# Two expert layers around an attention layer: one list of rows by pairs of experts in place of two lists by single experts

**Profile.** The page is one execution under the profiler, slowest core; times in us unless marked ns, Lnnn a source line. Parts: engine busy times, 40 slices in busy tenths (PEclk is TensorE's granted clock), DMA queues, the critical chain, the costliest instruction groups (busy, mean ns, idle before and its releaser), DMA issues. The chain is left out here.

```text
span 1549.2 us, 47378 instructions
## 1 busy us (share of the span) xinstructions
PE 1322.2 (85%) x17084; PEld 1188.1 (77%) x17084; DVE 1096.6 (71%) x2928; ACT 880.0 (57%) x1836; POOL 887.3 (57%) x1579
## 2 busy tenths in 40 slices
PE   7758888898468999999999999999997639988985
PEld 7648887788357888888888888888886538878885
DVE  7775563556277888999898998989986466553554
ACT  4434661555146777776676776776764236533562
POOL 3562565255635666667766676766767424561556
PEclk9878998999679999999999999999999769999997
DMA  8436863774101212223222232232222657646661
GB/s 251 166 111 195 272 225 138 257 241 157 54 17 30 48 45 50 55 59 81 64 64 70 63 79 65 63 84 56 71 59 55 199 160 248 232 174 241 200 226 69
DMA packets 218578, 193.42 MB, mean 125 GB/s; under 512 B 105189, under 2 KB 182251, under 8 KB 218353
## 3 DMA queue, kind: packets, MB, share of 16 engines
q1 hardware_dynamic: 184800, 114.06, 27.1%
q0 software_dynamic: 24576, 67.94, 11.9%
q10 hardware_dynamic: 8976, 8.40, 1.8%
HBM read 102.63 MB, written 94.01 MB: 127 GB/s over the span
## 5 line engine op out<-in xcount | busy, mean ns | idle before, releaser
L1737 DVE SCALAR_TENSOR_TENSOR raw_w<-attn_raw,taps,raw_w 128x256 f32<-128x256 f32 x576 | 239.8, 484 | 4.5 <-ACT raw_w L2146 4.4
L525 PE MATMUL ffn_both<-ws,ffn_xhi 128*128 x1152 | 204.2, 288 | 7.3 <-DVE ffn_xlo L743 3.8
L525 PEld LDWEIGHTS ffn_both<-ws,ffn_xhi 128*128 128x128 f32 x1152 | 163.2, 189 | 16.7 <-issue 16.6
L2424 POOL TENSOR_TENSOR attn_inv<-attn_inv,attn_term 64x14 f32<-64x14 f32 (+6 forms) x448 | 134.4, 300 | 35.1
L1337 PE MATMUL attn_fr<-attn_xhi,wqkv 128*128 128x256 f32 x768 | 140.1, 291 | 4.0 <-ACT attn_bth L2153 2.3
L2421 POOL TENSOR_TENSOR attn_term<-attn_small,attn_inv 64x14 f32<-64x14 f32 (+6 forms) x448 | 123.0, 275 | 32.6
L548 PE MATMUL ffn_yb<-ws,ffn_hhi 128*128 x576 | 125.6, 301 | 9.3 <-ACT ffn_hhi L875 3.1
L2463 POOL TENSOR_TENSOR attn_factors<-attn_squared,attn_powers 128x10 f32<-128x10 f32 x28 | 55.2, 1970 | 130.4 <-DVE attn_squared L1835 130.4
L743 DVE TENSOR_TENSOR ffn_xlo<-ffn_both,ffn_xhi 128x1024 fp32r<-128x1024 f32 x72 | 88.1, 1223 | 55.5 <-ACT ffn_xhi L865 31.3
L870 ACT ACTIVATE ffn_sil<-ffn_both 128x512 f32<-128x512 f32 x72 | 43.1, 598 | 144.1 <-PE ffn_both L525 121.0
L748 DVE TENSOR_TENSOR ffn_hid<-ffn_both,ffn_sil 128x512 f32<-128x512 f32 x72 | 49.7, 690 | 100.8 <-ACT ffn_sil L870 98.3
(11 more groups left out here) (342 smaller groups left out, 3867.4 us busy)
## 6 DMA issues: line engine op xcount, KB each, us to landing
ffn_xb<-second_rows SPq DMA_DIRECT2D x48, 259.0 KB
ffn_more_rows<-second_rows SPq DMA_DIRECT2D x48, 259.0 KB
raw_w<-second_rows SPq DMA_DIRECT2D x40, 259.0 KB
ffn_more_rows<-first_rows SPq DMA_DIRECT2D x64, 131.0 KB, 2.1
attn_xin<-x_after_first ACTq DMA_DIRECT2D x32, 256.0 KB, 2.7
attn_xres<-x_after_first SPq DMA_DIRECT2D x32, 256.0 KB
x_after_attention<-attn_xres SPq DMA_DIRECT2D x32, 256.0 KB
attn_xg<-x_after_attention SPq DMA_DIRECT2D x32, 256.0 KB, 3.4
```

The lines of the kernel that those rows point to most:

```text
L525: last = pe.matmul(hp[:, j, :], (xhi, xlo)[b][:, k % 2, q, j * P:(j + 1) * P], ws[:, bass.ds(experts[j], 1), a, q].rearrange("p o d -> p ( ...
L1737: dve.scalar_tensor_tensor(acc[:, j, r], raw[:, j, r, :, tap:tap + P], taps[:, j, r, tap:tap + 1], acc[:, j, r], ALU.mult, ALU.add)\
L2424: pool.tensor_tensor(v[:, j + 1:, 0:j], v[:, j + 1:, 0:j], term[:, 0:k, 0:j], ALU.subtract)\
```

**Starting point.**

| what | value |
|---|---|
| time, median of 3 | 1555.35 us (1553.88 to 1556.32) |
| the profiled execution: its time, its span | 1551.01 us, 1549.2 us |
| TensorE busy | 1322.2 us (85%) |
| VectorE busy | 1096.6 us (71%) |
| ScalarE, GpSimd busy | 880.0 and 887.3 us (57% each) |
| DMA | 193.42 MB, mean 125 GB/s |
| 0 to 111 us (first gate): VectorE busy, DMA share | 81.74 us, 0.54 |
| 111 to 121 us (first table): VectorE busy | 9.90 us |
| 236 to 253 us (between the halves): TensorE, ScalarE busy | 13.05, 3.79 us |
| scaling of 128x256 rows, ScalarE (L855), one | 589 ns |
| tap product of 128x256 with a factor for each partition, ScalarE (L2146), one | 501 ns |
| silu of 128x512, ScalarE (L870), one | 598 ns |
| product of 128x256 with a factor for each partition, VectorE (L1737), one | 484 ns |
| subtraction of 128x512 hidden parts, VectorE (L753), one | 683 ns |
| an indirect store, GpSimd (L936), one | 994 ns |

**Reference program.**

```python
def ffn_ref(x, gate_w, w1, w2, w3):            # 8192 tokens x 256, 8 experts, 128 hidden
    logits = xf @ gate_w
    scores = softmax(logits, axis=-1)
    top_scores, top_idx = top_k(scores, 2)
    scale = zeros((T, E)).at[arange(T)[:, None], top_idx].set(top_scores)
    xs = scale.T[:, :, None] * xf[None, :, :]
    h = silu(einsum('etd,edh->eth', xs, w1)) * einsum('etd,edh->eth', xs, w3)
    y = einsum('eth,ehd->etd', h, w2)
    return y.sum(axis=0)

x = x + 0.5 * ffn_ref(layernorm(x), gate_w, w1, w2, w3)
x = x + attention_ref(layernorm(x), ...)       # gated delta rule, 4 heads, chunks of 64
x = x + 0.5 * ffn_ref(layernorm(x), gate_w, w1, w2, w3)
```

**Modification.** Rows are listed once, by the pair of a token's two experts (28 pairs). A step takes 2 tiles of 128 rows (TS = 2) and puts each through both experts, so that a layer has (64 + 28) / 2 = 46 steps of 2 tiles in place of 36 steps of 4. The scores are applied inside silu and inside the hidden product. The low and high halves share nothing between two passes any more: the second list, its fills and the wait between the halves are gone. The products for w1 and w3 have two sets of PSUM buffers, and the order on TensorE is up(k), turn_rows(k+2), turn_hidden(k-1), down(k-2). GpSimd issues a step's two stores after the results alone. A list's partly filled tile starts earlier and rows already done are sent out of bounds; 128 rows of padding before each list are written during the gate.

```diff
+PAIRS = E * (E - 1) // 2
+TS = 2
+NTP = NT + PAIRS
+NST = NTP // TS
...
-                for k in range(start, end):
-                    now = table_row(k, 0, mybir.EngineType.PE, E - 1)
-                    up(k, now, k == start)
-                    if k + 2 < end:
-                        turn_rows(k + 2)
-                    if k > start:
-                        down(k - 1, of)
-                    turn_hidden(k)
-                    of = now
-                down(end - 1, of)
+            for k in range(NST):
+                experts.append(registers(2 * TS * k, 2 * TS * (k + 1), mybir.EngineType.PE, E - 1))
+                up(k, experts[k])
+                if k + 2 < NST:
+                    turn_rows(k + 2)
+                if k >= 1:
+                    turn_hidden(k - 1)
+                if k >= 2:
+                    down(k - 2, experts[k - 2])
...
             def hidden(k):
-                dve.wait_ge(sil_ready, k + 1)
                 wait(dve, hT_done, k - 1)
-                dve.tensor_tensor(hid[:, k % 2], hp[:, :, HF:], sil[:], ALU.mult).then_inc(hid_ready, 1)
+                for j in range(TS):
+                    dve.wait_ge(sil_ready, TS * k + j + 1)
+                    for e in range(2):
+                        last = dve.scalar_tensor_tensor(hid[:, k % 2, j, e], hp[k % 2][:, j, e, HF:],
+                                                        xw[k % NW][:, j, DM + 3 + e:DM + 4 + e], sil[:, j, e],
+                                                        ALU.mult, ALU.mult)
+                last.then_inc(hid_ready, 1)
...
             def silu(k):
                 act.wait_ge(up_done, k + 1)
                 wait(act, hid_ready, k)
-                act.activation(sil[:], hp[:, :, 0:HF], ACT.Silu).then_inc(sil_ready, 1)
+                for j in range(TS):
+                    for e in range(2):
+                        last = act.activation(sil[:, j, e], hp[k % 2][:, j, e, 0:HF], ACT.Silu,
+                                              scale=xw[k % NW][:, j, DM + 3 + e:DM + 4 + e])
+                    last.then_inc(sil_ready, 1)
...
-            def put(k, end):
+            def put(k):
                 pool.wait_ge(to_ready, k + 1)
-                for j in range(TPB):
-                    if j % 2 == 0:
-                        pool.wait_ge(y_ready, 2 * k + j // 2 + 1)
-                        if k + 2 < end:
-                            pool.wait_ge(up_done if j == 0 else hT_done, k + 3)
+                pool.wait_ge(y_ready, k + 1)
+                for j in range(TS):
                     pool.indirect_dma_start(
-                        out=rows2 if k < NSP else sums,
...
+                        out=sums, out_offset=bass.IndirectOffsetOnAxis(ap=to[:, k % NW, j:j + 1], axis=0),
...
             def choose(m):
...
-                dve.tensor_tensor(choice[:, 1], ranked[:], over(rank2[:]), ALU.is_equal).then_inc(pick, 1)
+                dve.tensor_tensor(code[:], rank1, rank2, ALU.add).then_inc(pick, 1)
                 dve.wait_ge(pick, n + 11)
...
+                dve.tensor_tensor(choice, codes[:].unsqueeze(1).broadcast_to([P, GB, PAIRS]), over(code[:], PAIRS),
+                                  ALU.is_equal).then_inc(pick, 1)
```

More of the change, by code:

```diff
@@ L18 @@
 NG = NT // GB
[L21 to L30, removed]
+PAIRS = E * (E - 1) // 2
+TS = 2
+NTP = NT + PAIRS
+NST = NTP // TS
+REGION = B * L + P
+ROW = DM + 5
+NROWS = PAIRS * REGION
+LEAD = 16
+GROUPS = [sum(E - 1 - b for b in range(a)) for a in range(E - 1)]
 EPS = 1e-5
@@ L115, in __init__ @@
[L115 to L134, removed]
@@ L136, in zeros @@
-    def zeros(self, dve, cleared):
[L137 to L146, removed]
+        self.first_row = sb("first_row", [P, PAIRS])
@@ new lines, in __init__ @@
+        self.tile_no = sb("tile_no", [P, 1])
+        self.tile_row = sb("tile_row", [P, 1])
+        self.pad = sb("pad", [P, ROW])
+        self.count = sb("count", [P, PAIRS])
+        self.count_i = sb("count_i", [P, PAIRS], I32)
+        self.tiles = [sb(f"tiles{n}", [P, LEAD + PAIRS]) for n in range(6)]
+        self.past = sb("past", [P, PAIRS + 1])
+        self.change = sb("change", [P, 4, PAIRS + 1])
+        self.changed = sb("changed", [P, 4, PAIRS + 1])
+        self.record = sb("record", [P, 4])
@@ new lines, in __init__, with constants, small @@
+        self.start = sb("start", [P, 1])
+        self.again = sb("again", [P, 1])
+        self.spread = sb("spread", [P, P])
+        self.late = sb("late", [P, P])
+    MADE = 22
+    def constants(self, pool, made, done):
+        def small(t, base, step, by_row):
+            pool.iota(t, [[step, t.shape[1]]], base=base, channel_multiplier=by_row,
+                      allow_small_or_imprecise_dtypes=True).then_inc(made, 1)
+        small(self.first_row[:], P, REGION, 0)
+        small(self.tile_no[:], 0, 1, 1)
+        small(self.tile_row[:], 0, 1, P)
+        pool.memset(self.pad[:, 0:DM], 0.0).then_inc(made, 1)
+        pool.memset(self.pad[:, DM + 1:], 0.0).then_inc(made, 1)
+        small(self.pad[:, DM:DM + 1], B * L, 1, 1)
+        pool.memset(self.change[:, 0], 0.0).then_inc(made, 1)
+        pool.memset(self.change[:, 1], 1.0).then_inc(made, 1)
+        pool.memset(self.change[:, 2], float(P)).then_inc(made, 1)
+        pool.wait_ge(made, done + 9)
+        pool.memset(self.change[:, 1, PAIRS:], 0.0).then_inc(made, 1)
+        for a in range(1, E - 1):
+            g = GROUPS[a]
+            pool.memset(self.change[:, 0, g:g + 1], 1.0).then_inc(made, 1)
+            pool.memset(self.change[:, 1, g:g + 1], float(a + 1 - (E - 1))).then_inc(made, 1)
@@ L147, in work_out @@
+    def zeros(self, dve, cleared):
+        for buf in self.tiles:
+            dve.memset(buf[:, 0:LEAD], 0.0).then_inc(cleared, 1)
+    def work_out(self, dve, ends, ident, step, recorded):
+        count, count_i, tiles, change, record = self.count, self.count_i, self.tiles, self.change, self.record
+        n = PAIRS + 1
+        dve.tensor_tensor(count[:], ends[:, 1:n], self.first_row[:], ALU.subtract).then_inc(step, 1)
         dve.wait_ge(step, 1)
@@ L150, in work_out @@
         dve.tensor_scalar(count_i[:], count_i[:], 7, None, ALU.arith_shift_right).then_inc(step, 1)
+        dve.tensor_tensor(change[:, 3], ends[:, 1:n + 1], ends[:, 0:n], ALU.subtract).then_inc(step, 1)
         dve.wait_ge(step, 3)
-        dve.tensor_copy(ntile[:, :, E:], count_i[:]).then_inc(step, 1)
-        dve.wait_ge(step, 4)
-        dve.tensor_scalar(skip[:], ntile[:, :, E:2 * E - 1], -float(P), float(REGION), ALU.mult, ALU.add)\
+        dve.tensor_copy(tiles[0][:, LEAD:], count_i[:]).then_inc(step, 1)
@@ L155, in work_out @@
+        dve.wait_ge(step, 5)
+        dve.tensor_scalar(change[:, 2, 1:], tiles[0][:, LEAD:], -float(P), float(REGION), ALU.mult, ALU.add)\
            .then_inc(step, 1)
[L156 to L167, removed]
+        for i in range(5):
+            if i > 0:
+                dve.wait_ge(step, 6 + i)
+            dve.tensor_tensor(tiles[i + 1][:, LEAD:], tiles[i][:, LEAD:], tiles[i][:, LEAD - (1 << i):LEAD + PAIRS - (1 << i)],
+                              ALU.add).then_inc(step, 1)
@@ L168, in work_out @@
         dve.wait_ge(step, 11)
-        dve.tensor_reduce(rows[:], skipped, AX.X, ALU.add).then_inc(step, 1)
-        dve.tensor_copy(tab[:, 0, :], expert[:].rearrange("p r t -> p (r t)")).then_inc(ready, 1)
+        dve.tensor_tensor(self.past[:], self.tile_no[:].broadcast_to([P, n]), tiles[5][:, LEAD - 1:], ALU.is_ge)\
+           .then_inc(step, 1)
         dve.wait_ge(step, 12)
-        dve.scalar_tensor_tensor(last_row[:], ntile[:, :, 2 * E - 1], float(P), self.first_row[:, :, E - 1],
-                                 ALU.mult, ALU.add).then_inc(step, 1)
@@ L174, in work_out @@
-        dve.tensor_tensor(rows[:], self.tile_row[:], rows[:], ALU.add).then_inc(step, 1)
+        dve.tensor_tensor(self.changed[:], change[:], self.past[:].unsqueeze(1).broadcast_to([P, 4, n]), ALU.mult)\
+           .then_inc(step, 1)
+        dve.wait_ge(step, 13)
+        dve.tensor_reduce(record[:], self.changed[:], AX.X, ALU.add).then_inc(step, 1)
         dve.wait_ge(step, 14)
-        dve.tensor_tensor(tab[:, 1, :].rearrange("p (r t) -> p r t", r=2), rows[:],
-                          last_row[:].unsqueeze(2).broadcast_to([P, 2, NTP]), ALU.min).then_inc(ready, 1)
@@ L179, in fill_ends @@
[L179 to L189, removed]
+        dve.tensor_tensor(self.start[:], record[:, 2:3], self.tile_row[:], ALU.add).then_inc(step, 1)
@@ new lines, in work_out, with turn @@
+        dve.wait_ge(step, 15)
+        dve.scalar_tensor_tensor(record[:, 2:3], record[:, 3:4], -float(P), self.start[:], ALU.add, ALU.min)\
+           .then_inc(recorded, 1)
+        dve.wait_ge(recorded, 1)
+        dve.tensor_tensor(self.again[:], self.start[:], record[:, 2:3], ALU.subtract).then_inc(step, 1)
+        dve.wait_ge(step, 16)
```

(138 more changed lines are left out.)

507 lines of the change are left out of this document (246 added, 261 removed).

**Predicted.** The prediction took TensorE to bound the expert steps at 5.19 us. Steps (-37 us), tables and last stores (-20) and the gate (+12) summed to -45 us, giving 1510 us with a range of 1484 to 1535.

**Outcome.** Run time went down by 3.3%.

The changed kernel takes 1503.04 us (median of 8 runs, 1499.68 to 1506.24), the kernel before 1553.83 us beside it (8 runs, 1550.38 to 1556.96). The ratio is 0.9672, with a 95% interval from 0.9657 to 0.9688: 51 us, or 3.3%, faster. The profiled execution has a span of 1497.9 us, where the one before had 1549.2.

The account below looks back on a forecast made before the run.

Parts of the forecast that it names:

- The step of 5.19 us: Expert layers: a changed step takes TensorE 2.92 + 0.40 + 1.87 = 5.19 us, with the other engines fitting under that.
- the ring of silus, hidden products and copies: Steps on ScalarE and VectorE: could exceed TensorE's 5.19 us; at 6.5 us, kernel about 1625 us; chance of slower 0.06.
- The saving in the steps: Expert layers: 46 steps of 5.19 us, 239 us, against some 260; 42 us saved in all, less 5 for stalls.
- 2.5 us for stalls: Expert layers: a deduction for stalls that stay, counted as 5 us in all against the 42 us saved.
- The reason given for the long steps before: Later steps of the kernel before: slower than the clean 5.59 us because their rows arrive over busy DMA queues.
- The shorter tables: Off the steps: a shorter table and no ends filled behind it save some 8 us at each of two places.
- The gate: Gate sums over 224 numbers, not 128: about 1 us in each of 8 first-layer rounds, part in attention; 12 us lost.
- The last stores: Last step of each expert layer: stores two tiles, not four, saving 2 us a layer.
- the sum of -45 us: Whole kernel: -37 us in the steps, -20 off the steps, +12 for the gate, giving -45 us.

**Why the prediction was right, and where it was not.**

The prediction was 1510 us with a range of 1484 to 1535; measured were 1503.04. The main cause of the gain is that TensorE goes through an expert layer without a wait: from a layer's first silu to its last it takes 229.2 us where it took 255.5 and 256.6, although it has 46 steps in place of 36. Two parts of the change bring that about. The second buffer of products, with the hidden values turned one step later, lets the step run at TensorE's own 5.18 us; with one buffer and the old order put back, and nothing else, the kernel took 1597.69 us, 35 more than the kernel before beside it, and its steps 6.16 us. The one list takes away the break between two halves; with a break put back alone the two layers grew by 34.6 us and the kernel took 1540.72. The bill of layer 1: the kernel before lost 32.3 - 5.6 = 26.7 us in the break and 223.2 - 34 x 5.59 = 33 us in longer steps, 60 us together; the changed kernel pays 229.2 - 35 x 5.59 = 33.5 us for its longer list; 26 us are left. Layer 2 gives the same within about 1 us. So the one list alone does not pay inside a layer: it takes away 26.7 us and costs 33.5, and the gain is made of the 33 us of longer steps. Two lists with the second buffer and the new order were not run; by the same numbers they would take 35 x 5.59 + 26.7 = 222 us a layer, an estimate that holds only if four stores a step no longer made the steps long.

Point by point:

- The step of 5.19 us, bound by TensorE: right. It was 5.18, in all later steps of both layers. ScalarE and VectorE kept out of its way, as was forecast; the ring of silus, hidden products and copies in ten smaller instructions, for which TensorE would have to wait and which was the named way to a slower kernel, did not set the pace with two buffers, but did so with one and the old order.
- The saving in the steps, 18.5 us a layer: the mechanism was right, the size too small. It was 26.3 and 27.3 us. The term took 46 full steps, 239 us, and 2.5 us for stalls; there were no stalls, and there are 45 intervals, of which the first two and the last are shorter (3.32, 3.75 and 4.74 us).
- The reason given for the long steps before, rows that arrive over busy DMA queues: wrong. With half of each row left out of the loads, and 155 GB/s in place of 223, the steps stayed at 6.7 us; with two of four stores left out they fell to 5.59. It was the indirect stores, issued four in a row, behind which a signal of TensorE was seen late: that of the products by 1.4 us in most steps of the second halves and of layer 2, that of the turned hidden values by 1.7 us in the first half of layer 1.
- The shorter tables, 8 us at each of two places: wrong, nothing was saved. GpSimd's scatters and not the table come last there. Before the first layer the table was ready at 115.7 us, and the last scatter's issue ended at 122.6. In the changed kernel the table was ready at 119.6, and the scatters ended at 131.2. Before the second layer it is 1256.1 and 1258.9 us in the kernel before, 1233.2 and 1238.1 in the changed one.
- The gate, 8 us lost in the first layer and 4 in the attention: about right for the first layer, open for the attention. The last slots of the first gate were ready at 114.34 us in place of 108.09 (in four other traced forms of the changed kernel at 112.97 to 117.41); the attention stage, with the last tail of stores left out, is 3.2 us longer, and from the first layer's last silu to the second's first it was anything from 881 to 888 us in five traced runs of the changed kernel and its forms, so that 3.2 us is not resolved.
- The last stores, 2 us a layer: from the last silu of the second layer to the end it was 13.6 us in place of 17.8, so 4.2 saved.
- Not foreseen: the first layer started 6.6 us later. The gate's 6.25 us is one part; the other is a scatter's issue that stood for 7.69 us under VectorE's operations, while two shorter links of the start gave some of it back (0.28 us in place of 2.59 from the last slots to the next scatter's issue, 8.3 in place of 10.3 from the last issue to the first product). With these operations moved behind the scatters, every issue took 0.96 us and the first product started 5.9 us earlier, 1.4 of it by an earlier gate.

So the sum of -45 us came near the measured -51 by luck, because two errors met: the saving in the layers and their last stores was set 20 us too small, and the 16 us counted for the tables did not come.

What stays open is how the stores hold the ring. The trace's semaphore events narrow it down: in a long step of the kernel before the signal of the products was set at 307.04 us, 1.40 after their modelled end at 305.64, and the signal of the first results, 1.6 us of TensorE's work further on, at 307.24, 0.01 after its own. So the signal was late, and TensorE's work, by the same records, was not. With the old order put back in the changed kernel the signal is late by 0.3 to 0.5 us; with two buffers and the deeper order silu follows within 0.2 us although stores run. What holds the signal no record shows, nor whether the number of the stores or their moment counts.

**What to carry to other kernels.**

Where a ring of engines sets a step, a second PSUM buffer and one more step of lag can be worth more than the work that a new layout saves or adds: here 18% more of TensorE's time in the steps (46 of 5.18 us, 238, against 36 of 5.59, 201) cost less than the waits that the change removed. A step's price is read where the step is typical: the clean steps at the start of a layer, before the first stores, were 1 us shorter than the later ones, and the reason for the difference needs a run, as a busy queue beside it is no proof. Before a saving is counted at a border between stages, look for what ends last there; a shorter chain beside a longer one brings nothing.

**What the runs showed of the hardware.**

A scatter's issue (an indirect DMA) on GpSimd stood for 7.69 us, not 0.96, while VectorE ran eight operations with two SBUF inputs back to back (7.02 us), and so in every traced run of the changed kernel's forms but the one that moved these operations (7.58 to 7.69). The Trainium skill says on the page "SBUF — State Buffer", in "Who interferes with whom", that a VectorE instruction with two SBUF inputs contends with a GpSimd instruction that reads SBUF; the 7.69 us agree with it. Yet in the kernel before the same eight operations only stretched the four issues beside them to 1.19 to 1.43 us each; why these two differ was not tried.

Indirect stores can slow a ring of engines that was not waiting for them in the step: four in a row made a step of 5.59 us one of 6.65, and two in a row one of 5.63 us one of 6.16, where TensorE waited ahead of its products; with two in a row that ended 0.64 us into the products, 5.59 stayed 5.59. In the long steps of the kernel before the late signal of TensorE reached ScalarE 0.90 and 0.95 us after the fourth store's issue had ended.

The Trainium skill says on the page "Perfetto Trace Analysis", in "Optimizing Tensor Performance", that independent groups of matmuls should rotate through different PSUM banks so that ScalarE and VectorE empty one beside the next group's matmuls. The runs agree: 5.18 us a step with two buffers of products, 6.16 with one and the order of work that goes with it.
